# Eight-core transformer block: a new step list, other ones matmuls ahead of the weight product, an early one-column exponential, a subtraction in quarters

### What is the reference?

```python
x = x + xattn0(layernorm(x), ctx)     # 8 heads of 64; each quarter of the queries sees 16 keys
x = x + ffn0(layernorm(x))            # 8 groups of 256 tokens, each with its own W1, W2; no activation between:
                                      #   h2 = (xg @ W1.T + b1) @ W2.T + b2
x = x + xattn1(layernorm(x), ctx)     # 16 heads of 16, sigmoid scores
x = x + slots(x)                      # soft mixture of experts:
    # xn = rms_norm(x, gamma_x); se = rms_norm(slot_embeds, gamma_slot)
    # logits = xn @ se.T; dispatch = softmax over the 8 experts; combine = softmax over all 1024 slots
    # slots = dispatch.T @ xn; h = gelu(slots @ w1); out = combine @ (h @ w2)
```

### Which lines change?

The step list is replaced by another one. In it the loads, the folds, the layer-norm steps and TensorE's steps stand in another order, mostly in the first 100 us. Instead of 8 `warm` steps of 4 matmuls (6 ahead of `keys`, one on each side of `fuse.0.0`) there are 13 of 2: 8 ahead of `keys`, one ahead of `fuse.0.0` and four (eight matmuls) between `fuse.0.0` and `fuse.0.1`. On ScalarE a one-column exponential stands ahead of all steps. The addition of epsilon of chains B and C moves from GpSimd's `rstd` to VectorE's `aggr`. GpSimd's subtraction for `wqo_lo`, one instruction of 1024 columns, becomes four of 256, and stands after `rstd.B.1` and ahead of `rstd.C.0` in GpSimd's order; before it stood after `rstd.B.2`.

The diff, with the step list cut to its first half:

```diff
@@ -43,48 +43,48 @@
 HF = 512
 HRING = 8
 LN_EPS, NORM_EPS = 1e-5, 1e-12
-WARM_UP = 4
+WARM_UP = 2
 WPARTS = 4
 WBUFS = 3
 
 
 
 
-ORDER = """fold.0.0 rstd.A.0 keys_out warm.0 warm.6 ld_k0 fold.0.1 warm.4 warm.2 rstd.A.1 ld_ctx warm.3 warm.5 keys ld_w.0.0 center
-stats.A.0 aggr.A.0 scores_max.0 values_out scores_out.0 heads_k_out warm.1 fold.0.2 fuse.0.0 ld_q0 softmax_sum.0 warm.7
-ld_w.0.1 softmax_rec.0 heads_k stats.A.1 fold.0.3 softmax_out.0 bias.0 heads_v_out aggr.A.1 rstd.B.0 ld_v0 fuse.0.1 softmax.0
-ld_xT.0 rstd.A.2 csplit.0 scores_max.1 values scores.0 fuse.0.2 scores_out.1 fuse.0.3 attend_out.0 stats.B.0 probsT_out.0
-heads_v softmax_sum.1 probsT.0 rstd.B.1 scores.1 ld_pack fold.1.0 attend.0 fuse.1.0 softmax_rec.1 l1_keys softmax.1 aggr.B.0
-softmax_out.1 l1_keys_out scores.2 ld_w.0.2 scores_max.2 l1_values_out rstd.A.3 rstd.C.0 rstd.B.2 scores_out.2 ld_x.0 probsT.1
-wqo_lo rstd.C.1 l1_values attend.1 normed.B.0 fuse.1.1 xT.B.0 fuse.1.2 scores.3 attend_out.1 stats.A.2 probsT_out.1 fold.1.1
-ld_w.0.3 fold.1.3 fuse.1.3 aggr.A.2 probsT.2 fold.1.2 ffn.0 xT.B.1 xT_out.B.0 attend.2 ld_b2 stats.B.1 softmax_sum.2 ld_o0
-stats.A.3 softmax.2 aggr.A.3 fold.2.2 rstd.B.3 softmax_rec.2 probsT_out.2 aggr.B.1 softmax_out.2 scores_max.3 bias.1 fuse.2.0
-normed.B.1 csplit.1 ffn_out.0 stats.C.0 scores_out.3 attend_out.2 fold.2.0 rstd.C.2 aggr.C.0 fuse.2.1 softmax_sum.3 fold.2.1
-xT_out.B.1 ffn.1 softmax.3 fold.2.3 normed.C.0 softmax_rec.3 wqo fold.3.0 fuse.2.2 probsT.3 stats.B.2 ld_x.1 ffn_out.1 xT.C.0
-aggr.B.2 ld_xT.1 softmax_out.3 fold.3.2 fuse.2.3 attend.3 query.0 fuse.3.0 normed.B.2 fold.3.3 ld_w.1.0 xT.B.2 probsT_out.3
-stats.C.1 xT_out.C.0 aggr.C.1 bias.2 sig.0.0 fold.3.1 xT.C.1 fuse.3.1 fuse.3.2 csplit.2 normed.C.1 attend_out.3 query_out.0
-ffn.2 sig.0.1 query.1 val.0.1 squares.1 val.0.0 squares.0 fuse.3.3 stats.B.3 xT_out.B.2 aggr.B.3 xT_out.C.1 se_scale xT.C.2
-sig.1.0 ffn_out.2 sig_out.0.1 stats.C.2 aggr.C.2 se_out.0 xT.B.3 normed.C.2 sig_out.0.0 sig_out.0.2 normed.B.3 sig_out.0.3
-query_out.1 proj.0 val_out.0.1 se_out.2 ffn.3 bias.3 se_out.1 twin proj_out.0 ld_xT.2 stats.D.0 sig.1.1 ld_kv1 query.2
-xT_out.C.2 rstd.C.3 aggr.D.0 val.1.1 val.1.0 csplit.3 sig_out.1.1 rstd.D.0 sig.2.0 xT.C.3 ffn_out.3 proj.1 xT_out.B.3
...
+ORDER = """fold.0.0 ld_ctx warm.0 ld_k0 warm.1 warm.2 warm.3 warm.4 warm.5 warm.6 warm.7 keys warm.8 fuse.0.0 center rstd.A.0 warm.9
+warm.10 warm.11 warm.12 fuse.0.1 keys_out heads_k ld_w.0.0 scores_max.0 rstd.A.1 fuse.0.2 ld_q0 ld_w.0.1 stats.A.0 rstd.B.0
+ld_v0 aggr.A.0 scores.0 fold.0.1 scores_out.0 values ld_w.0.2 values_out fold.0.2 fuse.0.3 heads_v heads_k_out ld_xT.0
+fold.0.3 bias.0 ld_xT.1 ld_x.0 softmax_sum.0 softmax_rec.0 softmax.0 probsT.0 softmax_out.0 scores.1 heads_v_out attend.0
+csplit.0 scores_max.1 rstd.A.2 probsT_out.0 ld_w.0.3 stats.A.1 fuse.1.0 fuse.1.1 aggr.A.1 attend_out.0 stats.B.0 scores_out.1
+l1_keys scores.2 aggr.B.0 rstd.A.3 fold.1.0 rstd.B.1 wqo_lo fold.1.1 softmax.1 ld_b2 fold.1.3 softmax_sum.1 xT.B.0 normed.B.0
+softmax_rec.1 softmax_out.1 l1_keys_out stats.A.2 scores_max.2 rstd.C.0 probsT.1 aggr.A.2 rstd.B.2 scores_out.2 ld_o0
+attend_out.1 probsT_out.1 fold.1.2 l1_values xT_out.B.0 stats.B.1 softmax_sum.2 softmax_rec.2 aggr.B.1 ld_pack softmax.2
+attend.1 fuse.1.2 ld_w.1.0 fuse.1.3 fold.2.2 softmax_out.2 stats.A.3 ffn.0 probsT.2 bias.1 ld_w.1.1 scores.3 ffn_out.0
+csplit.1 rstd.C.1 aggr.A.3 ld_x.1 probsT_out.2 fold.2.0 scores_max.3 attend.2 fuse.2.0 scores_out.3 fold.2.1 fuse.2.1
+attend_out.2 softmax_sum.3 fuse.2.2 xT.B.1 stats.C.0 aggr.C.0 probsT.3 fuse.2.3 xT.C.0 ffn.1 wqo softmax_rec.3 softmax.3
+xT.B.2 ld_w.1.3 attend.3 query.0 ld_kv1 fuse.3.0 ffn.2 xT.C.1 fold.2.3 sig.0.0 softmax_out.3 normed.B.1 stats.B.2 aggr.B.2
+l1_values_out fuse.3.1 ld_xT.2 normed.C.0 fuse.3.2 xT_out.B.1 bias.2 ld_w.1.2 normed.B.2 squares.1 query.1 probsT_out.3
+sig.0.1 ld_x.2 fuse.3.3 val.0.1 se_scale xT_out.C.0 val.0.0 csplit.2 ffn_out.1 sig.1.0 xT.C.2 stats.C.1 fold.3.0 attend_out.3
+rstd.B.3 xT.B.3 xT_out.B.2 ld_w.2.0 aggr.C.1 proj.0 fold.3.2 se_out.0 query_out.0 fold.3.3 ffn.3 normed.C.1 fold.3.1 squares.0
+stats.B.3 aggr.B.3 sig.1.1 xT_out.C.1 ffn_out.2 se_out.2 query.2 ld_xT.3 sig_out.0.1 val.1.1 se_out.1 rstd.C.2 ld_w.2.2
+sig_out.0.0 stats.C.2 val.1.0 normed.B.3 query_out.1 sig.2.0 sig_out.0.2 ld_x.3 aggr.C.2 bias.3 xT.C.3 sig_out.0.3 normed.C.2
+val_out.0.1 csplit.3 proj_out.0 xT_out.C.2 xT_out.B.3 sig_out.1.1 rstd.D.0 stats.D.0 ffn_out.3 aggr.D.0 stats.C.3 proj.1
+se_out.3 aggr.C.3 sig.2.1 sig_out.1.0 query.3 val.2.0 sig_out.1.3 sig_out.1.2 query_out.2 normed.C.3 val_out.1.1 sig_out.2.0
+sig_out.2.1 proj_out.1 normed.D.0 xT_out.C.3 rstd.C.3 sig_out.2.2 stats.D.1 val.2.1 xT.D.0 sig.3.0 sig_out.2.3 proj.2
...
@@ -220,7 +220,7 @@
         at = 0
         for name, n in [("bnA", 12), ("bnB", 12), ("bnC", 12), ("bnD", 12), ("mvA", 4), ("mvB", 4),
                         ("mvC", 4), ("mvD", 4), ("rsA", 2 * GROUPS), ("rsB", 2), ("rsC", 2), ("rsD", 2), ("veA", 2), ("veB", 2), ("veC", 2), ("veD", 2),
-                        ("mhalf", 8), ("mx", 16), ("sm", 16), ("rc", 16), ("ss", 8), ("rss", 8), ("gg", 2), ("warm", 3), ("qsum", 4),
+                        ("mhalf", 8), ("mx", 16), ("sm", 16), ("rc", 16), ("ss", 8), ("rss", 8), ("gg", 2), ("warm", 4), ("qsum", 4),
                         ("ncol", SM), ("mcol", SM), ("zcol", SM), ("rcol", SM), ("nrow", TILES)]:
             sc[name] = small[:, at:at + n]
             at += n
@@ -415,8 +415,10 @@
 
             def rstd(ch, g):
 
-                if ch != "D":
+                if ch == "A":
                     pool.wait_ge(st_ready[ch], 2 * g + 2)
+                    if g >= 1:
+                        pool.wait_ge(rs_ready[ch], g)
                     g_.tensor_scalar(sc["ve" + ch], sc["mv" + ch][:, 1:4:2], LN_EPS, None, ALU.add).then_inc(ve_ready[ch], 1)
                 pool.wait_ge(ve_ready[ch], g + 1)
                 rs = sc["rsA"][:, 2 * g:2 * g + 2] if ch == "A" else sc["rs" + ch]
@@ -446,7 +448,10 @@
 
             def wqo():
                 pool.wait_ge(wqo_hid, 1)
-                g_.tensor_tensor(wqo_lo[:, :], wqo_f[:, :], f(wqo_hi[:, :]), ALU.subtract).then_inc(wqo_lod, 1)
+                for i in range(4):
+                    part = slice(i * D, (i + 1) * D)
+                    last = g_.tensor_tensor(wqo_lo[:, part], wqo_f[:, part], f(wqo_hi[:, part]), ALU.subtract)
+                last.then_inc(wqo_lod, 1)
 
             def part(m):
 
@@ -617,6 +622,8 @@
                      "xT_out": xT, "softmax": softmax, "probsT_out": probsT, "l1_keys_out": l1_keys, "wqo": wqo, "csplit": csplit,
                      "se_out": se, "query_out": query, "sig_out": sig_, "val_out": val, "normed_out": normed, "L_out": logits, "fold": fold, "scale": scale,
                      "T_out": weights_T, "S_out": slots, "w1": w1_, "hidden_out": hidden, "e2": e2, "res_out": res, "procT_out": procT_, "proc_out": proc_}
+            act.wait_ge(consts, 1)
+            a_.activation(sc["warm"][:, 3:4], ones[:, 0:1], ACT.Exp).then_inc(warmed, 1)
             for name, *which in STEPS:
                 if name in steps:
                     steps[name](*which)
@@ -653,13 +660,16 @@
                 dve.wait_ge(bn_done[ch], 2 * g + 2)
                 for u in range(2):
                     v_.bn_aggr(sc["mv" + ch][:, 2 * u:2 * u + 2], sc["bn" + ch][:, 6 * u:6 * u + 6]).then_inc(st_ready[ch], 1)
-                if ch != "D":
+                if ch == "A":
                     return
 
 
-                dve.wait_ge(st_ready["D"], 2 * g + 2)
-                var = sc["mvD"][:, 1:4:2]
-                v_.tensor_scalar(sc["veD"], var, LN_EPS * NORM_EPS ** 2 / D, None, ALU.max).then_inc(ve_ready["D"], 1)
+                dve.wait_ge(st_ready[ch], 2 * g + 2)
+                var = sc["mv" + ch][:, 1:4:2]
+                if ch == "D":
+                    v_.tensor_scalar(sc["veD"], var, LN_EPS * NORM_EPS ** 2 / D, None, ALU.max).then_inc(ve_ready["D"], 1)
+                else:
+                    v_.tensor_scalar(sc["ve" + ch], var, LN_EPS, None, ALU.add).then_inc(ve_ready[ch], 1)
 
             def normed(ch, g):
                 dve.wait_ge(rs_ready[ch], g + 1)
```

More of the change, by code:

```diff
@@ new lines @@
+normed_out.D.0 sig.3.1 xT.D.1 aggr.D.1 query_out.3 L_part.0.0 val_out.2.1 val.3.0 sig_out.3.1 normed.D.1 rstd.D.1 sig_out.3.0
+ld_w.2.1 xT_out.D.0 proj_out.2 val.3.1 normed_out.D.1 L_part.1.0 sig_out.3.2 proj.3 stats.D.2 L_part.2.0 sig_out.3.3 aggr.D.2
+rstd.D.2 val_out.3.1 ld_qo xT.D.2 xT_out.D.1 L_part.2.1 normed.D.2 proj_out.3 stats.D.3 L_part.0.1 normed_out.D.2 aggr.D.3
+rstd.D.3 L_part.1.1 xT_out.D.2 ld_w.2.3 twin ld_w.3.2 xT.D.3 normed_out.D.3 L_part.1.2 normed.D.3 xT_out.D.3 L_part.0.2
+L_out.0 L_out.1 L_part.0.3 ld_slot L_part.1.3 ld_w.3.1 part.1 scale.0 scale.1 part.2 part.3 L_part.2.2 L_part.2.3 L_out.2
@@ new lines @@
+top.1 top.2 ld_w.3.0 T_out.0 T_out.1 L.3 T.0 scale.2 T.1 L_out.3 L.4 L.5 T.2 S.0 L_out.4 scale.3 scale.4 L_out.5 T.3 top.3 T.4
```

(9 more changed lines are left out.)

### Where does the old version spend its time?

One profiled execution on the slowest core, in us unless ns is written; L12 is line 12 of the kernel. 1 busy time (PEld: TensorE's weight loads), 2 busy tenths in 40 slices (PEclk: granted clock), 3 DMA queues, 4 the chain that ended last, 5 costly groups with the idle time before them and its releaser, 6 DMA issues.

```text
span 194.7 us, 3431 instructions; the slowest of 8 cores (193.9 to 194.7 us)
## 1 busy us (share of the span) xinstructions
PE 188.6 (97%) x1324; PEld 159.7 (82%) x1324; DVE 112.4 (58%) x235; ACT 112.5 (58%) x196; POOL 44.9 (23%) x54
## 2 busy tenths in 40 slices
PE   7999999999979999998999999999999999999995
PEld 7999979899868878767899789989999985685663
DVE  0052498897884487477555697795885950000054
ACT  0334344669758374658524979739837956846700
POOL 1001012141611170312610020000000791810810
PEclk9999999999999999999999999999999999999999
DMA  6999999999900000010060000000000000000001
GB/s 183 252 295 326 325 351 329 348 324 293 298 24 0 0 3 0 0 59 0 3 215 0 0 5 0 0 0 3 0 0 3 0 0 0 0 2 3 0 0 54
DMA packets 5489, 18.01 MB, mean 92 GB/s; under 512 B 609, under 2 KB 1121, under 8 KB 5090
## 3 DMA queue, kind: packets, MB, share of 16 engines
q1 hardware_dynamic: 5474, 17.80, 28.8%
HBM read 17.54 MB, written 0.26 MB: 91 GB/s over the span
## 4 chain that ended last, share of the span: by engine, by line
PE 88%; ACT 5%; DVE 3%; issue 2%; POOL 1%; DVEq 0%; ACTq 0%; POOLq 0%
PE psum L292 13%; PE psum L1035 13%; PE psum L294 13%; PE psum L293 13%; PE psum L936 5%; PE psum L1167 4%; PE psum L1093 4%; PE psum L1267 4%; PE psum L915 3%; PE psum L1003 2%; PE psum L1209 2%; PE psum L927 2%; PE psum L1109 2%; PE psum L1024 1%; DVE l_s L817 1%
## 5 line engine op out<-in xcount | busy, mean ns | idle before, releaser
L1035 PE MATMUL psum<-w12r 128*128 128x256 f32 x128 | 30.0, 381 | 0.2 <-DVE c_lo L635 0.2
L1035 PEld LDWEIGHTS psum<-w12r 128*128 128x128 f32 x128 | 23.5, 190 | 3.7 <-issue 0.8
L292 PE MATMUL psum<-e_lo,xn_hi 128*128 128x256 f32 x64 | 18.3, 287 | 0.0
L293 PE MATMUL psum<-e_hi,xn_lo 128*128 128x256 f32 x64 | 18.1, 283 | 0.0
L294 PE MATMUL psum<-e_hi,xn_hi 128*128 128x256 f32 x64 | 18.1, 283 | 0.0
L457 POOL TENSOR_TENSOR part_sum<-part_sum,l_s 128x1024 f32<-128x1024 f32 x6 | 14.3, 2387 | 15.2 <-ACT l_s L601 14.6
L862 DVE TENSOR_TENSOR resT<-resT,psum 128x256 f32<-128x256 f32 x1 | 0.4, 422 | 28.6 <-PE psum L1241 28.6
L420 POOL TENSOR_SCALAR small<-small 128x2 f32<-128x2 f32 x12 | 3.4, 282 | 55.2 <-DVE small L655 55.2
L292 PE MATMUL psum<-xTD_lo,se_hi 128*128 128x256 f32 (+1 forms) x44 | 15.5, 352 | 0.0
L597 ACT ACTIVATE hf<-psum 128x512 f32<-128x512 f32 x16 | 9.6, 598 | 10.0 <-PE psum L294 10.0
L645 DVE BATCH_NORM_STATS2 small<-xs 128x6 f32<-128x256 f32 x32 | 11.9, 413 | 5.5 <-DMA xs<-in_x 5.2
(11 more groups left out here) (183 smaller groups left out, 469.1 us busy)
## 6 DMA issues: line engine op xcount, KB each, us to landing
w12r<-in_fw SPq DMA_DIRECT2D x16, 512.0 KB, 16.2
xTA<-in_xT SPq DMA_DIRECT2D x4, 256.0 KB, 15.3
xs<-in_x SPq DMA_DIRECT2D x4, 256.0 KB, 14.9
slot_s<-in_slot SPq DMA_DIRECT2D x1, 1024.0 KB, 20.9
se_f<-in_slotT SPq DMA_DIRECT2D x1, 1024.0 KB, 23.2
w_f<-in_w SPq DMA_DIRECT2D x1, 1024.0 KB, 5.7
wo0s<-in_wo SPq DMA_DIRECT2D x1, 640.0 KB, 14.3
wk0s<-in_wk SPq DMA_DIRECT2D x1, 512.0 KB, 4.0
```

The lines of the kernel that those rows point to most:

```text
L292: nc.tensor.matmul(outp, lhs[0], rhs[1], start=start, stop=False, skip_group_check=True)
L293: nc.tensor.matmul(outp, lhs[1], rhs[0], start=False, stop=False, skip_group_check=True)
L1035: last = mm(bank[5][:, m * D:(m + 1) * D], w12r[g % WBUFS][:, w1c + m * P:w1c + (m + 1) * P], w12r[g % WBUFS][:, w2c:w2c + D], start=c == ...
```

### How long did it take before?

| what | value |
|---|---|
| median of 3 runs (lowest to highest) | 198.4 us (196.57 to 198.92) |
| the profiled execution | 196.64 us |
| its span, slowest core | 194.7 us |
| spans of the eight cores | 193.9 to 194.7 us |
| TensorE (PE) busy | 188.6 us, 97% |
| VectorE (DVE), ScalarE (ACT), GpSimd (POOL) busy | 112.4, 112.5, 44.9 us |
| DMA | 18.01 MB, most of it in the first 56 us |

### What was expected?

TensorE, busy 188.6 us (97% of the span), was taken to bound the kernel. Gains of 1.4 + 1.0 + 0.3 = 2.7 us, less 0.2 for new small gaps, gave 198.4 - 2.5 = 195.9 us, range 193.8 to 198.4.

### Did it help?

The kernel now needs 1.2% less time.

The changed kernel takes 194.68 us (median) where the kernel before takes 197.49 beside it: ratio 0.9881, 95% interval 0.9839 to 0.9922, which is 2.3 us less by that ratio, and 2.8 us by the medians. A second measurement of the same kernel gave 194.94 us and 0.9906 (0.987 to 0.9943). The span of the profiled execution fell from 194.7 to 192.4 us, and TensorE is still what bounds it.

A forecast was written before the change was run, and what follows sets the result against it.

The forecast's parts named there:

- The query's gap: Near 51 us: TensorE idles 1.20 us behind a normalization slowed by GpSimd's subtraction; quarters and an earlier place gain 1.0 us.
- The start: Up to the V heads (24.75 us before): fewer ones and an early table load; of some 3 us, about 1.4 kept.
- The keys, put at 6.1 us: At the start: leaving 8 of the 24 ones out lets the keys begin near 6.1 us.
- The early exponential: Ahead of everything: the 1.28 us table load is over before the first fold; first part near 9.0 instead of 12.2 us.
- a slow clock as its way to the other side: Start: TensorE pauses for the first fold, early rate some 10 us more, 3 to 4 us lost; slower by over 2%: 0.04.
- Behind the query: Epsilon's addition moved from GpSimd (0.31 us) to VectorE, with the gaps of 0.2 and 0.4 us behind: 0.3 us.
- Later stages: Stages after those gaps: hardly differ, as work there is gapless.

### Why was the prediction right, and where its terms were not?

The forecast was 195.9 us from 198.4, a fall of 2.5; measured were 2.3 us less by the ratio (0.9881, interval 0.9839 to 0.9922) and 2.8 by the medians, 194.68 us beside 197.49, inside the range of 193.8 to 198.4. The total was right, but two of its terms were off in opposite directions, by 0.7 and 0.8 us. That they cancel is luck.

**Main cause.** The kernel ends earlier because TensorE, 97% busy and 88% of the chain that ends last in the kernel before, passes 12 records of ones less and loses waits in its first 108 us. In the mean over the cores 0.7 us went ahead of the V heads (the product of the attention's values with the output weights, near 24 us), 0.9 us from there to the first query product, 1.1 us from there to the first transpose of slot weights; from that point to the last matmul both kernels take 84.4 us. The first share needs the early exponential, the second comes of ending one wait of 1.20 us, and the third comes with the new list without being traced to single steps.

**The query's gap: right in size.** The forecast was 1.0 us for a VectorE normalization held by GpSimd's 2.36 us subtraction. With only the subtraction cut into quarters, the kernel before got 0.95 us faster (ratio 0.9952, 0.9935 to 0.997): the pair of normalizations fell from 2.77 to 1.55 us, the stretch up to the query from 30.05 to 29.04. The new step list with the subtraction in one piece shortens the same stretch as much (29.08), as at the new place VectorE runs reductions and statistics, which a 2.36 us piece did not lengthen. Both together give 29.12. In the time the one piece (ratio 0.9923) can't be told from the quarters (0.9881 and 0.9906). So the cut and the list remove the same wait, each would do, and they don't add up. Moving the subtraction alone in the old list was not tried. The Trainium skill, "SBUF — State Buffer", section "Who interferes with whom", says that VectorE and GpSimd share a pair of ports which one instruction keeps until its end, that `tensor_scalar` can take the pair and that `tensor_reduce` never contends on this chip. The traces agree: `TENSOR_SCALAR` was held (2.77 us for two), `TENSOR_REDUCE` during the piece took its usual 0.42.

**The start: too large, and one landing was taken for all.** The forecast was 1.4 us at the V heads, out of 3 us for the first part of the weight product, "from 12.2" (its row has 12.05) to near 9.0. Measured were 1.8 us at the first part (11.53 to 9.76) and 0.7 at the V heads (24.28 to 23.57; in the second measurement 24.04, as one core lost clock). The step that was off is the landing of the loads. The forecast took the 7.98 us at which the slowest core had its first weights; over the cores they land at 8.69 us in the mean, before as after, the first subtraction on them takes 0.91 us, and the first part stands behind it at 9.76. The keys, put at 6.1 us, started between 6.2 and 8.7, as TensorE's ones passed at the slow rate until 4 to 7 us depending on the core and the key weights landed up to 8.6. The ones left out ahead of the keys are worth something: with eight of them put back there the first part starts 0.7 to 1.0 us later and the V heads 0.3 to 0.8. The eight ones behind the first part cost nothing: without them TensorE idles 1.0 to 2.2 us at that place on seven cores, for the second part's weights, and nothing is gained (ratio 0.9899).

**The early exponential: its direct worth was right, its second worth was missed.** The forecast let the 1.28 us table load drop out. Without the exponential the whole gain is gone: the changed kernel takes 197.14 us instead of 194.94, 2.0 us more by the ratios. One part is the delay, 1.0 to 1.5 us at the V heads. The other goes with TensorE's clock: the load lengthens the idle time ahead of the first part to as much as 1.9 us, and in the one execution with a trace the granted clock fell to 0.50 at the end of that pause, for some 3 us. The mean clock of 26 of 72 core executions was lower, against 1 of 32 with the exponential, and such cores took 2.0 us longer (194.73 against 192.70). The forecast had a slow clock as its way to the other side, at 3 to 4 us and in the changed kernel itself; there it befell 1 core execution of 32. What makes the clock fall is open: without the eight ones the pauses were as long, on most cores some two microseconds later, and it stayed full in the 24 core executions compared. The load does not act alone either: with the old list and its 24 ones ahead, the same early exponential moved the first part by nothing (11.56 against 11.53 us), because ones still filled the time. The Trainium skill, "ScalarE: Activation LUTs", section "What ACT_TABLE_LOAD costs", puts the load at about 1.28 us and a drain of 1.38 us with it. The traces agree on the load (1.28 us); a drain shows nowhere, as the first fold starts 0.02 us after the load, and the later loads start 0.01 to 0.02 us after the activation ahead of them.

**Behind the query: too small.** The forecast was 0.3 us, from moving the addition of epsilon and from gaps of 0.2 and 0.4 us; measured were 1.1 us (53.45 to 52.33). The addition gave nothing: with all the new code under the old list that stretch is 53.49 us, against 53.38 with the quarters alone. So it is the list. Of the two gaps that the forecast counted on, that of 0.23 us went and that of 0.41 us, ahead of the sigmoid attention's scores, stayed. One of 0.58 us, which it did not count, went, and one of 0.39 us came elsewhere. So 0.4 of the 1.1 us is marked idle time; the rest are waits too short to be marked, seen only as starts that lie further apart. Which reordering brings which of them was not tried.

**Later stages: right.** They were to differ hardly: from the first transpose of slot weights to the end it is 84.38 us before and 84.35 after.

### What carries over to other kernels?

Before a cut or a move is credited, look at what it removes: two edits that end the same wait are worth one of them, and each has to be tried alone in the old kernel. A long GpSimd instruction is to be placed where VectorE runs reductions, or cut, when a `tensor_scalar` on the critical way meets it. At the start of a kernel a table load belongs into the time before the first data land, and filler matmuls are worth their place where TensorE would wait for loads anyway: taking out eight gained nothing. A pause there can cost more than its length: without the early exponential 26 of 72 core executions had a lower clock.

### What did the runs show of the hardware that was not expected?

- The granted clock does not fall after every pause. Behind 1.40 us (one core of the changed kernel) and at the end of 1.92 us (one core without the exponential) it fell to 0.50 for about 3 us; after 1.89 us on another core, and after 2.22 us without the eight ones, it stayed at 1.00. The length of the pause alone does not tell which. With eight cores the slowest makes the time: the executions compared of the kernel without the exponential ran from 195.35 to 198.15 us.
- In the first microseconds the rate of TensorE and the granted clock of the profile disagree. The ones pass at 5 to 7 records per us until 4 to 7 us, at 9 to 12 after, while the row of the clock shows 1.00 from the first window on. The Trainium skill, "TensorE: Matmul & The Clock Gate", "Part 1: The HAM clock gate", says that the slow clock is the default and that activity lifts it. The rate bears this out, and the clock's row does not.
- A gap that the profile marks is less than the wait: 1.20 us marked, while the distance between the starts shrank by 1.55 us when it was gone.
